# Capped feed-forward: the routed down product as three fp32r products, its activations split by ScalarE and GpSimd, three steps behind

### What does this kernel compute?

```python
E, K, H, I, C = 32, 4, 128, 64, 128
logits = x @ gate_w.T
probs = jax.nn.softmax(logits, axis=-1)
topk_w, topk_idx = jax.lax.top_k(probs, K)
topk_w = topk_w / jnp.sum(topk_w, axis=-1, keepdims=True)
...
gu = jnp.einsum('ech,ehi->eci', buf[:, :C], w_gate_up)
expert_out = jnp.einsum('eci,eih->ech', _silu_and_mul(gu), w_down)
...
gate = jnp.where(pos < C, w_s, 0.0)[:, None]
routed = jnp.zeros_like(x).at[t_s].add(expert_out[e_s, slot] * gate)
shared = _silu_and_mul(x @ shared_w_gate_up) @ shared_w_down
return (routed + shared).reshape(b, s, h)
```

### What does the change do?

The routed down weights are split once into a high fp32r part and a low rest, by GpSimd during the rotary attention, one quarter per pass. In the capped feed-forward ScalarE copies each weighted activation to a high fp32r part, GpSimd subtracts it to get the low part, and TensorE forms the routed down product as three fp32r products: high x high, low weights x high, high weights x low. The shared expert's down product stays in float32. TensorE issues the down product three steps behind instead of one; VectorE's residual moves from the first to the third step of the next pass. To make room, three buffers of the state-space layer share one.

```diff
+    def hold_down(self, ctx):
+        width = E1 // 2 * P
+        self.down_high = ctx.enter_context(self.nc.sbuf_tensor("down_high", [P, width], F32R, side="left"))
+        self.down_low = ctx.enter_context(self.nc.sbuf_tensor("down_low", [P, width], F32R, side="left"))
...
 rotary_attention, GpSimd, once in each pass p:
+                cols = cuts[p]
+                whole = k.weights[4][:, down_at + cols.start:down_at + cols.stop]
+                pool.tensor_copy(k.down_high[:, cols], whole).then_inc(s["down_high"], 1)
+                pool.wait_ge(s["down_high"], p + 1)
+                pool.tensor_tensor(k.down_low[:, cols], whole, k.down_high[:, cols].bitcast(F32), ALU.subtract) \
+                    .then_inc(s["down_low"], 1)
...
 capped_ffn:
-    RING = 5
+    RING, LAG = 5, 3
...
+    routed = lambda g: g // N * (N - 1) + max(0, g % N - 1)
+    step = lambda c: c // (N - 1) * N + c % (N - 1) + 1
...
 TensorE:
             def down(g):
                 p, n = g // N, g % N
-                pe.wait_ge(s["act"], g + 1)
                 if n == 0 and p >= 1:
                     pe.wait_ge(s["done"], p)
-                rows = rows_of(n)
-                pe.matmul(k.bank[5][:], w("sd" if n == 0 else f"d{n - 1}")[0:rows, :], a[0:rows, g % 2, :],
-                          start=(n == 0), stop=(n == N - 1)).then_inc(s["down"], 1)
+                if n == 0:
+                    pe.wait_ge(s["act"], g + 1)
+                    pe.matmul(k.bank[5][:], w("sd")[0:64, :], a[0:64, g % 2, :], start=True, stop=False) \
+                        .then_inc(s["down"], 1)
+                    return
+                c = routed(g)
+                high, low = k.down_high[:, (n - 1) * P:n * P], k.down_low[:, (n - 1) * P:n * P]
+                pe.wait_ge(s["a_high"], c + 1)
+                pe.matmul(k.bank[5][:], high, a_high[:, c % LAG, :], start=False, stop=False)
+                pe.matmul(k.bank[5][:], low, a_high[:, c % LAG, :], start=False, stop=False)
+                pe.wait_ge(s["a_low"], c + 1)
+                pe.matmul(k.bank[5][:], high, a_low[:, c % LAG, :], start=False, stop=(n == N - 1)) \
+                    .then_inc(s["down"], 1)
...
-                if g >= 1:
-                    down(g - 1)
-            down(ALL - 1)
+                if g >= LAG:
+                    down(g - LAG)
+            for g in range(ALL - LAG, ALL):
+                down(g)
...
 ScalarE:
+            def cut_a(g):
+
+                if g % N == 0:
+                    return
+                c = routed(g)
+                act.wait_ge(s["act"], g + 1)
+                if c >= LAG:
+                    act.wait_ge(s["down"], step(c - LAG) + 1)
+                act.activation(a_high[:, c % LAG, :], a[:, g % 2, :], ACT.Copy).then_inc(s["a_high"], 1)
...
                 act.activation(th[0:rows, i, :], k.bank[i][0:rows, :], ACT.Tanh, scale=0.5).then_inc(s["tanh"], 1)
+                if g >= 5:
+                    cut_a(g - 5)
...
+            for g in range(ALL - 5, ALL):
+                cut_a(g)
             follow.rest()
...
 GpSimd:
-            for p in range(1, PASSES):
-                prepare_gpsimd(k, pool, s, p)
+            for g in range(ALL):
+                c = routed(g)
+                if g // N + 1 < PASSES:
+                    gpsimd(pool, g // N + 1, g % N + 2)
+                else:
+                    follow.slot(g % N)
+                if g % N:
+                    pool.wait_ge(s["a_high"], c + 1)
+                    if c >= LAG:
+                        pool.wait_ge(s["down"], step(c - LAG) + 1)
+                    pool.tensor_tensor(a_low[:, c % LAG, :], a[:, g % 2, :], a_high[:, c % LAG, :].bitcast(F32),
+                                       ALU.subtract).then_inc(s["a_low"], 1)
...
 VectorE, weigh(g):
-                if g >= 2:
+                if g >= 2 and (g - 2) % N:
+                    dve.wait_ge(s["a_low"], routed(g - 2) + 1)
+                elif g >= 2:
                     dve.wait_ge(s["down"], g - 1)
...
+                if g >= N and g % N == LAG - 1:
+                    residual(g // N - 1)
                 if g:
                     weigh(g)
-                if g >= N and g % N == 0:
-                    residual(g // N - 1)
...
 state_space:
-    right, gate = sb("ssm_right", [P, T]), sb("ssm_gate", [P, 2, T])
-    conv, tc, xs = sb("ssm_conv", [P, T]), sb("ssm_tc", [P, T]), sb("ssm_xs", [P, 2, T])
+    rest = sb("ssm_rest", [P, 2, T])
+    right, tc = rest[:, 0, :], rest[:, 1, :]
```

More of the change, by code:

```diff
@@ L963, in rotary_attention @@
     s = k.semaphores("rot", ["proj", "roped", "q", "k", "km", "vm", "cleared", "scores", "max", "probs", "turned", "pt", "pv",
-                             "links", "inv", "wide", "wide_t", "shares", "ot", "y", "done", "up_high", "up_low"] + PREP)
+                             "links", "inv", "wide", "wide_t", "shares", "ot", "y", "done", "up_high", "up_low", "down_high",
+                             "down_low"] + PREP)
     w = lambda name: k.w(G, name)
@@ L1193, in _ @@
             pool.wait_ge(k.up_loaded[1], 16)
+            pool.wait_ge(k.w_loaded[4], 16)
+            down_at, _ = k.group_at[4][0]["d0"]
             def widen(p):
@@ L1568, in capped_ffn @@
     CW = (4, 6)
-    RING = 5
+    RING, LAG = 5, 3
     ALL = PASSES * N
-    s = k.semaphores("ffn1", ["dve", "g", "u", "cw", "tanh", "g_read", "u_read", "act", "down", "done"] + PREP + ROUTE)
+    s = k.semaphores("ffn1", ["dve", "g", "u", "cw", "tanh", "g_read", "u_read", "act", "a_high", "a_low",
+                              "down", "done"] + PREP + ROUTE)
     w = lambda name: k.w(G, name)
@@ L1621, in prepared, with programs @@
         pe.wait_ge(s["r_rows"], 1)
+    routed = lambda g: g // N * (N - 1) + max(0, g % N - 1)
+    step = lambda c: c // (N - 1) * N + c % (N - 1) + 1
     def run(nxt):
+        a_high, a_low = sb("ffn1_a_high", [P, LAG, T], F32R), sb("ffn1_a_low", [P, LAG, T], F32R)
         th, p1, a = sb("ffn1_th", [P, 2, T]), sb("ffn1_p1", [P, RING, T]), sb("ffn1_a", [P, 2, T])
         with nc.Block(no_gpsimd_drain=True) as block:
-            programs(nxt, block, th, p1, a)
-    def programs(nxt, block, th, p1, a):
+            programs(nxt, block, th, p1, a, a_high, a_low)
+    def programs(nxt, block, th, p1, a, a_high, a_low):
         @block.sync
@@ L1797, in state_space @@
     left = sb("ssm_left", [P, NB, L + 2])
-    right, gate = sb("ssm_right", [P, T]), sb("ssm_gate", [P, 2, T])
-    conv, tc, xs = sb("ssm_conv", [P, T]), sb("ssm_tc", [P, T]), sb("ssm_xs", [P, 2, T])
+    rest = sb("ssm_rest", [P, 2, T])
+    right, tc = rest[:, 0, :], rest[:, 1, :]
+    gate = sb("ssm_gate", [P, 2, T])
+    conv, xs = sb("ssm_conv", [P, T]), sb("ssm_xs", [P, 2, T])
     z, e, u, ln, fix = (sb(f"ssm_{name}", [P, T]) for name in ("z", "e", "u", "ln", "fix"))
-    delta, dx, rest = sb("ssm_delta", [P, T]), sb("ssm_dx", [P, T]), sb("ssm_rest", [P, 2, T])
+    delta, dx = sb("ssm_delta", [P, T]), sb("ssm_dx", [P, T])
     parts = sb("ssm_parts", [P, 2, 3, T], BF16)
@@ L1863, in scalar @@
             act.wait_ge(s["right"], p + 1)
-            act.activation(right[:], k.bank[7][:], ACT.Identity, bias=w("b_right")).then_inc(s["right_in"], 1)
+            act.activation(right, k.bank[7][:], ACT.Identity, bias=w("b_right")).then_inc(s["right_in"], 1)
         if n == 21:
@@ L1867, in scalar @@
             act.wait_ge(s["right_in"], p + 1)
-            act.activation(gate[:, p % 2, :], right[:], ACT.Tanh, scale=0.5).then_inc(s["tanh_r"], 1)
+            act.activation(gate[:, p % 2, :], right, ACT.Tanh, scale=0.5).then_inc(s["tanh_r"], 1)
             act.wait_ge(s["conv"], p + 1)
-            act.activation(tc[:], conv[:], ACT.Tanh, scale=0.5).then_inc(s["tanh_c"], 1)
+            act.activation(tc, conv[:], ACT.Tanh, scale=0.5).then_inc(s["tanh_c"], 1)
             k.table(act, "natural_log_exp_and_others")
@@ L1929, in vector @@
             dve.wait_ge(s["tanh_c"], p + 1)
-            link(dve.scalar_tensor_tensor(conv[:], tc[:], 1.0, conv[:], ALU.add, ALU.mult))
+            link(dve.scalar_tensor_tensor(conv[:], tc, 1.0, conv[:], ALU.add, ALU.mult))
         if n == 24:
@@ L1934, in vector @@
             dve.wait_ge(s["tanh_r"], p + 1)
-            dve.scalar_tensor_tensor(gate[:, p % 2, :], gate[:, p % 2, :], 1.0, right[:], ALU.add, ALU.mult) \
+            dve.scalar_tensor_tensor(gate[:, p % 2, :], gate[:, p % 2, :], 1.0, right, ALU.add, ALU.mult) \
                 .then_inc(s["gate"], 1)
@@ L2123, in hybrid_kernel @@
                 k.hold_up(second, 1)
+                k.hold_down(second)
             following = PLAN[n + 1](k, n + 1) if n + 1 < LAYERS else None
```

### What did one profiled run look like?

The page is one execution under the profiler, slowest core; times in us unless marked ns, Lnnn a source line. Parts: engine busy times, 40 slices in busy tenths (PEclk is TensorE's granted clock), DMA queues, the critical chain, the costliest instruction groups (busy, mean ns, idle before and its releaser), DMA issues. The chain is left out here.

```text
span 2033.3 us, 23699 instructions
## 1 busy us (share of the span) xinstructions
PE 1793.9 (88%) x7574; PEld 933.8 (46%) x7581; DVE 1527.7 (75%) x2505; ACT 869.3 (43%) x2055; POOL 704.0 (35%) x802
## 2 busy tenths in 40 slices
PE   5879998999998899889998999878887888789998
PEld 2336654555554565456655555422222323235555
DVE  5868875555555488656666887699999999988887
ACT  2225544555545454345554333544353543333332
POOL 3633222433333222312120000167677676550000
PEclk8989999999999899979998999989999999899999
DMA  6000000000000000010000000000000000000000
GB/s 239 1 0 0 1 0 1 1 1 1 1 1 1 1 1 1 0 43 1 1 2 1 1 0 1 11 5 7 10 0 16 0 16 1 0 1 0 0 1 21
DMA packets 9771, 19.94 MB, mean 10 GB/s; under 512 B 1072, under 2 KB 8368, under 8 KB 8752
## 3 DMA queue, kind: packets, MB, share of 16 engines
q1 hardware_dynamic: 9648, 18.42, 2.7%
HBM read 14.22 MB, written 1.05 MB: 8 GB/s over the span
## 5 line engine op out<-in xcount | busy, mean ns | idle before, releaser
L2046 POOL TENSOR_TENSOR ssm_hc<-ssm_h,ssm_cm 128x512 f32<-128x512 f32 x256 | 334.7, 1309 | 151.9 <-DVE ssm_h L2090 151.2
L2090 DVE TENSOR_TENSOR_SCAN ssm_h<-banks,ssm_dbx 128x512 f32<-128x512 f32 x256 | 309.6, 1210 | 2.3 <-DVE ssm_dbx L2082 2.3
L337 PE MATMUL banks<-ffn_x_high,up_high 128*128 128x512 f32 x544 | 286.2, 526 | 11.1 <-ACT ffn_s1g L872 9.6
L1992 PE MATMUL banks<-ssm_hc,const 128*128 128x512 f32 x512 | 270.4, 610 | 12.2 <-DVE ssm_gated L2067 9.3
L2030 ACT ACTIVATE banks<-banks,a_neg 128x510 f32<-128x510 f32 x256 | 167.1, 659 | 245.1 <-PE banks L1979 244.0
L338 PE MATMUL banks<-ffn_x_low,up_high 128*128 128x512 f32 x544 | 216.3, 398 | 0.0
L339 PE MATMUL banks<-ffn_x_high,up_low 128*128 128x512 f32 x544 | 215.5, 396 | 0.0
L1515 POOL TENSOR_SCALAR wide_pin<-wide_pin,wide_rden 128x256 f32<-128x256 f32 x256 | 117.6, 478 | 226.2 <-DVE wide_rden L1533 226.2
L373 POOL TENSOR_TENSOR x_norm<-x_centred,x_square 128x512 f32<-128x512 f32 x32 | 41.3, 1292 | 424.2 <-ACT x_square L368 424.2
L1710 ACT ACTIVATE ffn_th<-banks 128x512 f32<-128x512 f32 (+1 forms) x136 | 80.5, 597 | 241.1 <-PE banks L339 204.5
L2082 DVE TENSOR_TENSOR ssm_dbx<-banks,ssm_bm 128x512 f32<-128x512 f32 x256 | 170.9, 668 | 10.7 <-PE banks L1982 8.7
(11 more groups left out here) (227 smaller groups left out, 3387.6 us busy)
## 6 DMA issues: line engine op xcount, KB each, us to landing
ssm_packed<-ssm_parts SPq DMA_DIRECT2D x48, 64.0 KB, 2.0
up_whole<-in_up SPq DMA_DIRECT2D x1, 2304.0 KB, 15.2
weights<-in_weights SPq DMA_DIRECT2D x1, 2048.0 KB, 22.8
up_whole<-in_up SPq DMA_DIRECT2D x1, 2048.0 KB, 8.1
half<-in_half SPq DMA_DIRECT2D x1, 1440.0 KB, 18.2
weights<-in_weights SPq DMA_DIRECT2D x1, 1168.0 KB, 25.5
weights<-in_weights SPq DMA_DIRECT2D x1, 1152.0 KB, 8.2
const<-in_const SPq DMA_DIRECT2D x1, 1042.0 KB, 10.2
```

The costliest lines, as they stand in the source:

```text
L337: pe.matmul(out, w_high, x_high, start=True, stop=False)
L1992: pe.matmul(k.bank[5][:], k.c("hot")[:, P - row:2 * P - row], hc[:, i % HOLD, :], start=(i % NP == 0), stop=(i % NP == NP - 1)).then_inc(s ...
L2046: pool.tensor_tensor(hc[:, i % HOLD, :], h[:, i % HOLD, :], cm[:, i // NP % 2, :], ALU.mult) \
L2090: dve.tensor_tensor_scan(h[:, n % HOLD, :], k.bank[DELTA[n % AHEAD]][:], dbx[:, n % AHEAD, :], 0.0, ALU.mult, ALU.add).then_inc(s["h"], 1)
```

### What were the times without the change?

| | us |
|---|---|
| median of 3 runs | 2046.48 (2037.02 to 2046.71) |
| profiled execution, its own time | 2035.04 |
| its span | 2033.3 |
| PE busy | 1793.9 (88%) |
| DVE busy | 1527.7 (75%) |
| ACT busy | 869.3 (43%) |
| POOL busy | 704.0 (35%) |

### Faster or slower?

Change in run time: +1.3%.

The changed kernel takes 2066.05 us (2065.64 to 2069.52, 4 runs) against 2041.75 us (2034.91 to 2046.71) of the kernel before: ratio 1.0134, 95% interval 1.0100 to 1.0168. It is slower, by 24.3 us.

The account below looks back on a forecast made before the run. It took TensorE to bound most steps and VectorE the four or so routing steps per pass. Terms: -13 (products) - 15 (lag) + 8 (stage ends) + 2 (VectorE) = -18 us, so 2028 us, range 2009 to 2045.

Parts of the forecast that it names:

- Three fp32r products save 0.13 us a step: Routed down product on TensorE: 0.72 us of issue in place of 0.85, over 128 routed steps 17 us, about 13 counted.
- The lag removes half of TensorE's waits: Capped feed-forwards: issuing the down product three steps behind hides late routing; half of 30.3 us idle time, 15 us, saved.
- VectorE gives back 2 or 3 us in routing steps: Routing steps: VectorE waits for the low part of two steps before, some 0.6 us after its hidden product; costs 2 or 3 us.
- The ends of the stages cost 8 us: Feed-forward ends: five queued cuts cost roughly 3 us more per stage; state-space pieces interleaved on the first stage's GpSimd, 2 us.
- The split of the down weights in the rotary stage is free: Rotary stage: splitting the down weights adds about 2.5 us per pass to a mostly idle GpSimd, at no cost.
- The way to the other side: Feed-forward steps: tanh, copy, subtract, weighting chain becomes the limit, 0.2 us more over 136 steps, 2072 us; slower given 0.12.

### Why was the prediction wrong?

It said 2028 us, 18 us less than the 2046.48 us that it started from. The kernel takes 2066.05 us, 24.3 us more than the 2041.75 us of the kernel before, ratio 1.0134 (1.0100 to 1.0168).

**The main cause.** GpSimd's 128 new subtracts of 128x512, 1.3 us each, hold up VectorE. While one runs, a VectorE operation with two inputs in SBUF, or a cast or a tensor-scalar operation from SBUF to SBUF, ends only after it. Of the VectorE operations that began when a subtract still had longer to run than they need, all 30 of these kinds ended 0.08 to 0.55 us after it, and those with an input in PSUM kept their usual length. The split of x_norm went from 0.68 to 1.70 us and a routing operation from 0.29 to 1.18 us, 12.8 us of VectorE time in the first feed-forward.

TensorE works in order, so it waits for what VectorE gives late: 2.25 to 2.56 us, twice in each of the six passes that also carry the routing of the next pass. Behind nine of these twelve waits its granted clock was 0.50 for about 3.5 us. With the subtracts narrowed to 8 columns, and all else kept, the kernel took 2026.6 us and the six passes fell from 322.0 to 290.1 us. TensorE's idle time in them fell from 37.0 to 20.8 us and its busy time from 285.0 to 269.3 us, with the clock at 1.00 throughout: about half of the cost is waiting and half is the clock that fell behind the waits.

The low part is also ready sooner then. With fills of 0.92 to 1.02 us in place of the reading, which give most of that delay back, the kernel took 2031.4 us and the six passes 291.7 us. So 30.3 of the 31.9 us come from the hold-up and not from the latency of the low part, but for the 0.3 to 0.4 us by which the fills were shorter. In the kernel's time, each against the kernel before beside it, the full subtracts cost 24.3 us, the narrow parts gain 10.5 us and the fills 6.3 us: the fills keep 30.6 of the 34.8 us.

The Trainium skill, SBUF — State Buffer, section Who interferes with whom, says that VectorE and GpSimd share a port pair as an exclusive lock, taken by 2-port modes (copies, casts, tensor-scalar) and, against a GpSimd operation that reads SBUF, by VectorE operations with two SBUF inputs. The trace agrees: 1.17 us for a cast of 0.23 us, 1.70 us beside a reading subtract, 0.68 us beside a fill that only writes, and 0.28 us for an operation with one input in PSUM.

**Three fp32r products save 0.13 us a step, 13 us in all.** The way was right and the size a little low: steady steps went from 2.49 to 2.33 us, 0.16 us, and with narrow low parts TensorE is busy 269.3 us in the six passes, 19.2 us less than the 288.5 us before.

**The lag removes half of TensorE's waits, 15 us, so that both together bring 28 us.** The sum came out once the hold-up is gone: with narrow low parts the six passes took 25.1 us less than before and the last pass of the second stage 2.1 us less (35.6 against 37.75 us). But that is in part luck, for the lag's term was too large and the products' too small. TensorE's idle time in the six passes fell only from 26.8 to 20.8 us, with the fills as with the narrow parts, and the waits for late routing stayed, at 1.24 us each. In the changed kernel itself the idle time grew, to 37.0 us.

**VectorE gives back 2 or 3 us in routing steps, since it waits for the low part.** This is the step that failed most. It priced GpSimd's subtract by its duration and by the wait for its result. What the subtract does to VectorE while both run was put at nothing. It is worth about 30 us in the six passes. In the last pass of the first stage it is at most 2.0 us: narrow parts made that pass 4.7 us shorter (76.1 to 71.4 us), but with the fills it took 74.1 us, so more than half of this is GpSimd's time and not the hold-up.

**The ends of the stages cost 8 us: about 3 us each for queued cuts, and 2 us for interleaved pieces.** The second stage's end was sized about right: 38.0 us against 35.6 us with narrow parts. The first was mis-sized: its last pass grew by 17.6 us (58.5 to 76.1 us). The state-space stage can't begin before its packed rows are stored. Its pieces stood behind cuts in the in-order queues of GpSimd and ScalarE, and from the first split to the first store it took 14.7 us in place of 5.9 us. With GpSimd's pieces put ahead of the low parts, and ScalarE's ahead of the last cuts, the pass fell by 9.9 us, and the kernel took 16.3 us more than before in place of 24.3 (2053.34 us, ratio 1.0075). Of the 17.6 us, the order holds 9.5 to 9.9, the length of the low parts 4.7, and 3.4 stay unexplained.

**The split of the down weights in the rotary stage is free.** Right as far as can be measured: put alone into the kernel before it gave a ratio of 1.0006 (0.9991 to 1.0021). The rotary stretch of the profiled executions went from 225.8 to 232.4 us, but with the clock, 0.93 to 0.90; another kernel with the same split took 225.7 us at 0.93. GpSimd's added work there was 7.3 us, 1.8 us a pass in place of the 2.5 us estimated.

**The way to the other side was to be the chain tanh, copy, subtract, weighting as the step's limit, 0.2 us more a step.** It isn't: steady steps shortened by 0.16 us. With the subtract in quarters VectorE waited longer for low parts, 35.2 against 21.9 us, and the kernel took 17.6 us more than before in place of 24.3 (2054.72 us, ratio 1.0079). That way was priced at 2072 us (0.2 us for 136 steps are 27 us, so 2074 by its own terms), near the measured 2066.05, but by luck: the kernel was slower for other reasons.

**Both causes together.** With the subtracts narrowed and the order at the handoff changed, the kernel takes 2015.67 us, ratio 0.9891 (0.9869 to 0.9912). It leaves out 504 of 512 columns of the low parts, so this is what the rest of the change is worth without its GpSimd work, and not the time of a kernel that does all of it.

### What carries over to other kernels?

Before work goes to an idle GpSimd, list what VectorE does in the same stretch: operations with two SBUF inputs, and casts and tensor-scalar operations in SBUF, each can be held until a GpSimd instruction that reads SBUF ends, while those with an input in PSUM ran on. Price also what the engine behind VectorE loses, its clock included: here that was TensorE, and its clock was half of the cost. If such work must be there, cutting the GpSimd instruction into shorter ones can help: here it gave back 15.4 us in the six passes though the work itself took longer, cost 5.4 us in the two last passes, where GpSimd's own time counts, and left the kernel 6.7 us better. Where one stage's pieces ride in another stage's queues, look at each engine's order again after adding work to it, at the handoff above all: a piece behind something that waits for a third engine inherits that wait.

### What did the runs show of the hardware?

- Of the twelve waits of TensorE of 2.25 to 2.56 us in the six passes, with the clock at 1.00, nine were followed by about 3.5 us at 0.50; a wait of 3.55 us for x_norm was followed by 7 us of it, in which the float32 product of 64 rows took 2.07 us. With the subtract in quarters six waits were 1.92 or 1.93 us, and four were followed by such a stretch. With narrow parts no wait in these passes was over 1.58 us, before the change none over 1.49 us, and the clock stayed at 1.00 in them.
- An estimate from these rows: at half speed 3.5 us are worth 1.75 us, so nine such stretches cost about 16 us of TensorE's time, and a wait of 2.5 us with its stretch costs about 4.3 us where TensorE is the limit. In the last pass of the first feed-forward the mean clock was 0.82, 0.87 with the order changed, and 0.89 with both edits.
- A GpSimd subtract of 128x8 took 0.20 us, one of 128x128 0.46 us and one of 128x512 1.29 us. The four quarters follow each other with some overlap and took 1.74 us together.
